# Cross-attention and FP4 feed-forward on one core: the setup rewritten, with the first query projection inside it and two quantisation steps of the weight pieces on GpSimd

### What is the reference?

```python
def xattn(h, ctx):                       # x: (2, 2048, 512), ctx: (2, 77, 512), 16 heads of 32
    q, k, v = h @ Wq.T + bq, ctx @ Wk.T + bk, ctx @ Wv.T + bv      # split into heads
    scores = q @ k.T / sqrt(32) + causal # position t sees context 0..t
    return softmax(scores) @ v @ Wo.T + bo

def fp4(x):                              # blocks of 16 along the last dimension
    scale = max(max(abs(block)) / 6, 1e-12)
    return round_to_grid(block / scale, [0, .5, 1, 1.5, 2, 3, 4, 6]) * scale

x = x + xattn(layernorm(x), ctx)
h = fp4(layernorm(x))
h = silu(h @ fp4(w_gate).T) * (h @ fp4(w_up).T)      # 1408 wide
x = x + fp4(h) @ fp4(w_down).T
```

### Which lines change?

- The setup's buffers now lie in the room of the gate and up weights `wguh` and `wgul`, and the four natural weights have a buffer each. Wk is loaded in two halves, Wq comes second, and Wv and Wo follow.
- The first tile's q projection, scores and exponentials are in the setup, ahead of the turning of Wv and Wo; the iterations start with 1. Piece 2 is transposed behind the q projection of tile 1.
- The values are placed in `vbd` by separate DMAs for each batch, with a semaphore each.
- The division of a piece by its block scale and the multiplication back (`divide`, `rescale`) are on GpSimd, in the setup and in all iterations; they were on VectorE. GpSimd's loop runs over iterations now, with row scale and bias add of tile `a + 2` behind piece `a + 2`.
- VectorE's and ScalarE's setup orders follow. The pieces' other steps stay on VectorE.

The diff, cut:

```diff
+ROW = 2 * FF
+KEPT = 3 * P
+ROOM = ROW - KEPT
+class Setup:
+    def __init__(self, nc):
+        with ExitStack() as sctx:
+            def row(*tiles):
+                sctx.enter_context(nc.sbuf_tensor(f"kept_{tiles[0][0]}", [P, KEPT], F32))
+                made = [sctx.enter_context(nc.sbuf_tensor(name, shape, F32)) for name, shape in tiles]
+                used = sum(int(np.prod(shape[1:])) for _, shape in tiles)
+                sctx.enter_context(nc.sbuf_tensor(f"left_{tiles[0][0]}", [P, ROOM - used], F32))
+                return made
+            self.w_nat = [row((f"w_nat{i}", [P, EC, E]))[0] for i in range(4)]
+            self.wkt, self.wvt = row(("wkt", [P, EC, E]))[0], row(("wvt", [P, EC, E]))[0]
+            self.cin, self.ctxT = row(("cin", [CTX, B, E]), ("ctxT", [P, EC, B, CTX]))
+            self.bv_all, self.bias_nat = row(("bv_all", [CTX, E]), ("bias_nat", [EC, 2, P]))
 class Shared:
 
 
     def __init__(self, ctx, nc):
         sb = lambda name, shape, dt=F32: ctx.enter_context(nc.sbuf_tensor(name, shape, dt))
+        self.setup = Setup(nc)
...
+            sps("under_q", [P, 512])
+            kp = sps("kp", [P, 2, 512])
+            sps("under_s", [P, 512])
             tp = sps("tp", [P, TP, E])
...
+        def run(eng, iteration, a):
...
+            def load_weight(i, w):
+                sp.dma_start(w_nat[i][:], w.rearrange("(c p) d -> p c d", p=P)).then_inc(w_loaded[i], 16)
+            for d, loaded in ((0, w_loaded[0]), (E // 2, w_loaded[4])):
+                sp.dma_start(w_nat[0][:, :, d:d + E // 2],
+                             Wk.rearrange("(c p) d -> p c d", p=P)[:, :, d:d + E // 2]).then_inc(loaded, 16)
+            sp.dma_start(cin[:], ctx_in.rearrange("b s d -> s b d")).then_inc(in_loaded, 16)
             for i, row in enumerate((bq, bk)):
                 sp.dma_start(bias_nat[:, i, :], row.rearrange("(c p) -> c p", p=P)).then_inc(in_loaded, 16)
-            sp.dma_start(cin[:], ctx_in.rearrange("b s d -> s b d")).then_inc(in_loaded, 16)
-
-            def load_weight(i, w):
-                if i >= 2:
-                    sp.wait_ge(wt_done, (i - 1) * EC)
-                sp.dma_start(w_nat[i % 2][:], w.rearrange("(c p) d -> p c d", p=P)).then_inc(w_loaded[i], 16)
-
-            load_weight(1, Wv)
-            for dst, row in ((bv_all, bv), (bo_all, bo)):
-                sp.dma_start(dst[:], row.rearrange("(a n) -> a n", a=1).to_broadcast(dst.shape)).then_inc(rows_loaded, 16)
+            load(0)
+            load_weight(1, Wq)
             load_piece(0)
-            load(0)
-            load_weight(2, Wq)
+            load(1)
+            load_weight(2, Wv)
+            sp.dma_start(bv_all[:], bv.rearrange("(a n) -> a n", a=1).to_broadcast(bv_all.shape)).then_inc(bv_loaded, 16)
+            sp.dma_start(bo_all[:], bo.rearrange("(a n) -> a n", a=1).to_broadcast(bo_all.shape)).then_inc(rows_loaded, 16)
             load_piece(1)
-            load(1)
             load_weight(3, Wo)
             for t in range(2, RING):
                 load(t)
             load_piece(2)
             load_piece(3)
 
-            sp.wait_ge(v_ready, B)
             sp.wait_ge(const_ready, 3)
             sp.wait_ge(zeroed, 2)
-            for c in range(PV_CHUNKS):
-                rows, h0, h1 = pv_chunk(c)
-                for h in range(h0, h1 + 1):
-                    lo, hi = max(h * CTX, c * P), min((h + 1) * CTX, c * P + rows)
-                    sp.dma_start(vbd[lo - c * P:hi - c * P, :, :, c, (h - h0) * VW:(h - h0 + 1) * VW],
-                                 vext[lo - h * CTX:hi - h * CTX, :, :, h, :]).then_inc(v_placed, 16)
+            for b in range(B):
+                sp.wait_ge(v_ready, b + 1)
+                for c in range(PV_CHUNKS):
+                    rows, h0, h1 = pv_chunk(c)
+                    for h in range(h0, h1 + 1):
+                        lo, hi = max(h * CTX, c * P), min((h + 1) * CTX, c * P + rows)
+                        sp.dma_start(vbd[lo - c * P:hi - c * P, b, :, c, (h - h0) * VW:(h - h0 + 1) * VW],
+                                     vext[lo - h * CTX:hi - h * CTX, b, :, h, :]).then_inc(v_placed[b], 16)
...
+            def add_bias(t):
                 pool.wait_ge(xn_ready, t + 1)
                 pool.tensor_tensor(xin[:, t % RING, :], xin[:, t % RING, :], bo_all[:], ALU.add).then_inc(xb_ready, 1)
+            def divide_piece(n):
+                wquant.divide(pool, n + 1, w_in[:, n % 2, :])
+            def rescale_piece(n):
+                if reached(n):
+                    pool.wait_ge(wT_done, n)
+                wquant.rescale(pool, n + 1, w_q[:]).then_inc(wq_ready, 1)
+            def iteration(a, n, down=None):
+                if piece(n):
+                    divide_piece(n)
+                    rescale_piece(n)
+                if valid(a + 2):
+                    row_scale(a + 2)
+                    add_bias(a + 2)
...
+            row_scale(0)
+            row_scale(1)
+            divide_piece(0)
+            rescale_piece(0)
+            divide_piece(1)
+            pool.wait_ge(rows_loaded, 16)
+            add_bias(0)
+            rescale_piece(1)
+            row_scale(2)
+            divide_piece(2)
+            add_bias(1)
+            add_bias(2)
+            rescale_piece(2)
+            run(pool, iteration, 1)
...
+            def lows_of(n):
+                return max(0, min(n - EC, EC)) + max(0, n - 3 * EC)
             def weight_transposed(i):
 
-                pe.wait_ge(w_loaded[i], 16)
                 for d in range(EC):
                     n = i * EC + d
+                    pe.wait_ge(w_loaded[4 if i == 0 and d >= EC // 2 else i], 16)
                     if n >= TP:
-
                         pe.wait_ge(wth_ready, n - TP + 1)
-                        if n - TP >= 2 * EC:
-                            pe.wait_ge(wtl_ready, n - TP - 2 * EC + 1)
+                        if reached(lows_of(n - TP + 1)):
+                            pe.wait_ge(wtl_ready, lows_of(n - TP + 1))
+                    if i == 3 and n % TP < 2:
+                        pe.wait_ge(v_ready, n % TP + 1)
...
+                if isinstance(n, int):
+                    pe.wait_ge(xnl_ready, (1, 2, 2)[n] if n < 3 else min(n, T))
+                    if n == 2:
+                        pe.wait_ge(wl_ready, 2)
...
+                    pe.wait_ge(v_placed[0], 16 * PLACED)
+                    pe.wait_ge(wth_ready, 4 * EC)
+                    pe.wait_ge(wtl_ready, 2 * EC)
+                elif isinstance(t, int) and t == 1:
+                    pe.wait_ge(v_placed[1], 16 * PLACED)
...
+                if isinstance(a, int) and a == 1:
+                    transpose_piece(2)
...
             weight_transposed(0)
             biases()
             weight_transposed(1)
+            transpose_xn(0)
             keys()
+            project_q(0)
+            weight_transposed(2)
+            transpose_q(0)
+            values(0)
             transpose_piece(0)
-            values(0)
-            transpose_xn(0)
+            scores(0)
+            transpose_xn(1)
             values(1)
             transpose_piece(1)
-            weight_transposed(2)
             weight_transposed(3)
-            run(pe, iteration)
+            run(pe, iteration, 1)
...
             weight_high(0)
             weight_high(1)
+            xn_high(0)
             wquant.shift(act, 1)
+            q_copy(0)
+            weight_high(2)
             piece_high(0, False)
             wquant.shift(act, 2)
-            xn_high(0)
+            xn_high(1)
+            exps(0)
             piece_high(1, False)
-            weight_high(2)
             weight_high(3)
-            run(act, iteration)
+            wquant.shift(act, 3)
+            piece_high(2, False)
+            run(act, iteration, 1)
...
-                    wquant.divide(dve, n + 1, w)
...
-                if piece(n):
-                    piece_quantised(n)
...
+            def piece_scales(n):
+                dve.wait_ge(piece_loaded, 16 * (n + 1))
+                wquant.block_max(dve, w_in[:, n % 2, :])
+                if reached(n):
+                    dve.wait_ge(wq_ready, n)
+                wquant.block_scale(dve, n + 1)
+                wquant.invert(dve, n + 1)
+                wquant.negate(dve, n + 1)
+            def piece_rounded(n):
+                wquant.make_magic(dve, n + 1)
+                wquant.add_magic(dve, n + 1)
+                wquant.take_magic(dve, n + 1)
+            dve.wait_ge(ident_ready, 1)
+            dve.tensor_copy(ident16[:], ident[:])
+            norm_stats(0)
             biases()
-            iteration(-2, 0)
-            iteration(-1, 1)
+            norm_apply(0)
+            weight_low(1)
+            xn_low(0)
+            norm_stats(1)
+            piece_scales(0)
+            keys()
+            norm_apply(1)
+            piece_rounded(0)
+            q_bias(0)
+            piece_scales(1)
             values(0)
+            piece_low(0, False)
```

(123 more changed lines are left out.)

### Where does the old version spend its time?

One profiled execution on the slowest core, in us unless ns is written; L12 is line 12 of the kernel. 1 busy time (PEld: TensorE's weight loads), 2 busy tenths in 40 slices (PEclk: granted clock), 3 DMA queues, 4 the chain that ended last, 5 costly groups with the idle time before them and its releaser, 6 DMA issues.

```text
span 1229.2 us, 21244 instructions
## 1 busy us (share of the span) xinstructions
PE 1193.4 (97%) x6994; PEld 1088.9 (89%) x6994; DVE 1010.7 (82%) x1771; ACT 469.4 (38%) x1141; POOL 105.5 (9%) x239
## 2 busy tenths in 40 slices
PE   6799999999999978899999999999999999999998
PEld 5688888888888868899999999999999999999997
DVE  6899999999999964788788878878878878877865
ACT  3465656556565632223223223222322322322321
POOL 2011111111111100000000000000000000000000
PEclk9899999999999989999999999999999999999999
DMA  6111112121232314433522432432342352253240
GB/s 238 20 52 66 62 51 77 51 78 52 97 117 85 120 62 196 73 55 66 96 54 54 100 62 54 96 65 54 85 76 54 66 95 54 55 100 60 54 89 27
DMA packets 91314, 94.33 MB, mean 77 GB/s; under 512 B 54396, under 2 KB 62764, under 8 KB 91155
## 3 DMA queue, kind: packets, MB, share of 16 engines
q1 hardware_dynamic: 91283, 93.95, 32.1%
HBM read 58.48 MB, written 23.94 MB: 67 GB/s over the span
## 4 chain that ended last, share of the span: by engine, by line
PE 59%; DVE 2%; issue 0%; ACT 0%; DVEq 0%; ACTq 0%
PE u_ps L171 7%; PE u_ps L173 6%; PE u_ps L172 6%; PE g_ps L171 6%; PE g_ps L173 6%; PE g_ps L172 6%; PE d_ps L1167 6%; PE d_ps L1169 6%; PE d_ps L1168 6%; PE xn_ps L285 1%; PE u_ps L1167 0%; PE u_ps L1169 0%; PE u_ps L1168 0%; DVE hquant_amax L116 0%; DVE hqf L1286 0%
## 5 line engine op out<-in xcount | busy, mean ns | idle before, releaser
L1272 DVE TENSOR_TENSOR hid<-u_ps,silu 128x352 f32<-128x352 f32 x128 | 66.7, 521 | 137.8 <-PE u_ps L173 137.5
L171 PE MATMUL g_ps<-wguh,xnh 128*128 128x352 f32 x512 | 168.5, 329 | 8.8 <-ACT silu L1206 3.8
L171 PE MATMUL u_ps<-wguh,xnh 128*128 128x352 f32 x512 | 169.0, 330 | 1.7 <-DVE hid L1272 1.7
L173 PE MATMUL g_ps<-wguh,xnl 128*128 128x352 f32 x512 | 166.0, 324 | 0.0
L173 PE MATMUL u_ps<-wguh,xnl 128*128 128x352 f32 x512 | 165.9, 324 | 0.0
L172 PE MATMUL u_ps<-wgul,xnh 128*128 128x352 f32 x512 | 165.9, 324 | 0.0
L172 PE MATMUL g_ps<-wgul,xnh 128*128 128x352 f32 x512 | 165.7, 324 | 0.0
L755 ACT ACTIVATE probs<-s_ps,nsmax 128x77 f32<-128x77 f32 x512 | 114.1, 374 | 119.7 <-DVE nsmax L839 119.7
L1206 ACT ACTIVATE silu<-g_ps 128x352 f32<-128x352 f32 x128 | 58.9, 460 | 221.5 <-PE g_ps L173 218.1
L1167 PE MATMUL d_ps<-wd,hqh 128*128 128x512 f32 x330 | 128.9, 391 | 0.0
L1169 PE MATMUL d_ps<-wd,hql 128*128 128x512 f32 x330 | 128.6, 390 | 0.0
(11 more groups left out here) (145 smaller groups left out, 2451.1 us busy)
## 6 DMA issues: line engine op xcount, KB each, us to landing
scale_wide<-st_dram SPq DMA_DIRECT2D x248, 88.0 KB, 3.9
xin<-in_x_dram SPq DMA_DIRECT2D x32, 256.0 KB, 2.8
x_dram<-x SPq DMA_DIRECT2D x32, 256.0 KB, 2.0
xin<-x_dram SPq DMA_DIRECT2D x32, 256.0 KB, 2.9
out_dram<-y SPq DMA_DIRECT2D x32, 256.0 KB, 2.0
wd_dram<-wd_out SPq DMA_DIRECT2D x11, 512.0 KB, 3.6
wd<-wd_dram SPq DMA_DIRECT2D x1, 5632.0 KB, 16.2
w_in<-in_L_ffn_w_gate_dram SPq DMA_DIRECT2D x11, 256.0 KB, 2.9
```

The costliest lines, as they stand in the source:

```text
L171: pe.matmul(out, lh, rh, start=(i == 0), stop=False)
L173: last = pe.matmul(out, ll, rh, start=False, stop=(i == n - 1))
L1272: dve.tensor_tensor(hid[:, c * GU_N:(c + 1) * GU_N], u_ps[:, c % 2, 0:GU_N], silu[:, c % 2, :], ALU.mult).then_inc(hid_ready, 1)
```

### How fast was the old version?

| | before |
|---|---|
| median of 3 executions | 1228.95 us (1228.74 to 1230.34) |
| the profiled execution | 1230.99 us |
| its span in the trace | 1229.2 us |
| TensorE matmul busy | 1193.4 us, 97% |
| VectorE busy | 1010.7 us, 82% |
| ScalarE busy | 469.4 us, 38% |
| GpSimd busy | 105.5 us, 9% |

### Faster or slower?

The edit hardly moved the run time (-0.39%).

| | before | changed |
|---|---|---|
| median of 8 executions each, same chips | 1228.84 us (1224.97 to 1230.34) | 1223.91 us (1222.55 to 1224.85) |
| ratio, 95% interval | | 0.9961 (0.9947 to 0.9974) |
| the profiled execution, its span | 1230.99, 1229.2 us | 1223.61, 1221.8 us |
| VectorE busy | 1010.7 us | 970.4 us |
| GpSimd busy | 105.5 us | 176.0 us |

The changed kernel is faster by 4.9 us, 0.4%.

The account below looks back on a forecast made before the run. The prediction took TensorE to bound the kernel nearly everywhere, with gaps only in the first 60 us. Waits -9.6, new waits +3.5 and clock -2.4 gave -8.5 us from 1228.95 us: 1220.5 us, range 1216.5 to 1226.5 us.

Parts of the forecast that it names:

- the main cause: Setup, first 60 us: the first q projection, scores and exponentials fill TensorE's gaps, 9.6 us idle from 20 to 60 us.
- GpSimd's part wins and loses nothing: Iterations: with two operations moved to GpSimd, the piece is ready at about 210.2 us, before TensorE takes it at 211.34 us.
- The feared case: Iterations: GpSimd needs twice as long with a broadcast scale, piece 1.5 us late in each of 30, 1265 us; slower 0.11.
- About 3.5 us come back as new waits: Setup: of TensorE's 9.6 us idle time, about 3.5 us return as waits for VectorE's chain before iteration 1.
- The chain named: Setup: VectorE's order before iteration 1, weight lows, then piece 2 with GpSimd's multiplication, which TensorE must wait for.
- The clock stays at 1.00, 2.4 us: Two middle stretches of 20 to 60 us, granted clock 0.83: at 1.00 their 14.2 us of work lose 2.4 us.
- The shift passes to the end whole: Behind the setup: the start's shift of -8.5 us reaches the kernel's end undiminished, as TensorE is full there.

### Why was the prediction right, and where its terms were off?

The forecast was 1220.5 us with a range of 1216.5 to 1226.5 us; measured were 1223.91 us, 4.9 us less than before. The direction, the range and the main cause (fewer waits of TensorE in the first 60 us) held; two terms of the sum, the new waits and the clock, did not, and one gain of 2.3 us was not in it. The range did not need that gain: with the old allocation the time was 1225.3 us.

**The main cause of the gain is the new setup: TensorE waits less in the first 60 us.** The first q projection, scores and exponentials run in gaps where TensorE waited before. Ahead of the q projection of tile 2 TensorE had waited 16.4 us, now 11.8 us, and that projection starts at 55.07 instead of 59.92 us. In four traces with the old setup the transpose of q of tile 5 stands at 102.3 to 103.4 us, in four with the new one at 97.6 to 98.2 us. With the new setup, but the division and multiplication of pieces 3 to 32 back on VectorE, the kernel took 1222.0 us beside 1229.8 us. With the whole change but the identity and constants allocated first, as before, it took 1225.32 us beside 1229.25 us, ratio 0.9966 (0.9949 to 0.9983). So the new setup is shown to gain, without the later pieces and without the addresses.

What inside the setup does it is not shown. Its order changed, and so did its buffers and loads, and seven divisions and multiplications that VectorE had ahead of its bias add for q of tile 1 went to GpSimd. Everything up to that bias add, before and then after (columns: stretch, length, TensorE matmul, weight load, VectorE, ScalarE, GpSimd busy, granted clock, DMA share, GB/s):

```profile
0.00:54.46 54.46, 38.67 (x203) 29.43 (x203) 40.06 (x76) 20.72 (x46) 11.03 (x24) 0.94 0.45 145
```

```profile
0.00:49.26 49.26, 38.15 (x203) 29.52 (x203) 35.45 (x68) 20.41 (x46) 18.08 (x30) 0.93 0.48 154
```

The bias add comes 5.2 us earlier, with 4.6 us less work on VectorE ahead of it and only 0.6 us less idle time. So VectorE's relief in the setup may be a good part of the gain. Against it speaks that the kernel before with the steps of pieces 2 to 32 on GpSimd, three of the seven among them, gained nothing (1230.1 us beside 1229.8 us). No run has the new order with these steps on VectorE.

**"GpSimd's part wins and loses nothing": right for the iterations, open for the setup.** The kernel before with the two quantisation steps of each later piece on GpSimd took 1230.1 us beside 1229.8 us, ratio 1.0004 (0.9994 to 1.0014). TensorE has no gap in those iterations, so VectorE's time was worth nothing there, and in the iteration looked at the piece is ready 1.06 us before TensorE takes it, where the forecast had 1.1 us. The feared case, GpSimd twice as slow with a broadcast operand, did not come: its operation takes 1.06 us, and the longest of the 66, a division in the setup, took 1.88 us.

**"About 3.5 us come back as new waits": too small.** From 20 us on the waits fell from 9.5 to 4.6 us (0.36, 1.80, 0.70, 0.62 and 1.15 us), so this term came out as 4.9 us of gain instead of 6.1 us. The chain named, VectorE's order up to piece 2, was the right one in the main: 3.0 us of the 4.6 us end with VectorE's results, 0.6 us with GpSimd's piece 2, and 1.1 us with ScalarE's copies, which the forecast did not name. When the second batch's values were taken from PSUM before the statistics and scales that stood ahead of them, TensorE's wait of 1.80 us went, and 3.04 us for VectorE's low part of Wo came instead; the time, 1224.0 us, did not move. The first q transpose came 16.4 us earlier and the second only 4.8 us. Most of the difference of 11.6 us is no loss: 9.9 us of TensorE's work (Wo, the values, pieces 0 and 1) now stand between the two, and only 1.7 us are longer idle time.

**"The clock stays at 1.00, 2.4 us": this step failed.** The half-rate stretches moved instead of going. The kernel before ran at a granted clock of 0.50 in 31.6 to 34.2 us, behind a wait of 2.88 us, and again for a part of 43.9 to 48.3 us. The changed kernel ran at 0.50 in 41.0 to 43.2 us, behind its waits at Wo, and for a part of 11.4 to 17.0 us, behind the wait for Wq. The rows, before and then after (the granted clock is the third number from the end, 0.50 is 1.2 GHz and 1.00 is 2.4 GHz):

```profile
31.60:34.20 2.60, 2.58 (x12) 2.43 (x13) 1.76 (x3) 1.20 (x2) 0.00 (x0) 0.50 0.18 26
43.90:48.30 4.40, 4.40 (x16) 3.07 (x17) 4.19 (x9) 1.05 (x5) 0.00 (x0) 0.61 0.22 60
```

```profile
11.40:17.00 5.60, 5.07 (x31) 4.76 (x32) 3.43 (x6) 2.77 (x5) 0.00 (x0) 0.70 1.03 360
41.00:43.20 2.20, 2.20 (x9) 1.81 (x8) 1.39 (x3) 1.11 (x2) 1.51 (x2) 0.50 0.17 25
```

TensorE's busy time ahead of the q projection of tile 2 is nearly the same, 43.4 and 43.1 us, so the clock gave back 0.3 us at most. Taking the clock's whole loss as gain assumed that no wait would be left that is followed by such a stretch.

**"The shift passes to the end whole": right through the attention, not behind it.** Between the two traces the transpose of q comes 4.17 us earlier at tile 5, 4.16 us at tiles 6 and 26 and 3.86 us at tile 31. Behind it two things came on top that the forecast did not have:

- The feed-forward loop became 2.3 us faster (680.25 to 677.95 us from the first to the last down projection) because the gate and up weights, the identity and the constants lie elsewhere. The kernel before with only their allocation swapped had 677.96 us, and the changed kernel with the old allocation 680.26 us.
- The passage from attention to feed-forward (from the last transpose of q to the first down projection) took from 84.3 to 89.3 us in two executions of the kernel before, at a mean granted clock of 1.00 and 0.92. In the four traces with the old setup it took 86.7 us in the mean, with the new one 87.6 us; so few traces don't show whether the new setup makes it longer. With 4.9 us at tile 5 (the means of the four traces each) the parts add up to 4.9 + 2.3 - 0.9 = 6.3 us by the traces, where the medians of many executions give 4.9 us, with an interval of 3.2 to 6.5 us. By medians the addresses are worth 1.7 us: with only the allocation swapped the kernel before took 1227.54 us beside 1229.25 us, ratio 0.9985 (0.9970 to 1.0001).

So the centre was 3.4 us too low. The forecast booked 1.2 us of waits and 2.1 to 2.4 us of clock too much, and did not foresee 2.3 us of addresses, which makes up for most of that. About 2 us are left. The passage may be 0.9 us of them; for the rest no cause is shown, and it is no larger than the interval leaves open.

It stays open by what mechanism the addresses act, and whether the weights' move or that of the identity and constants does it; neither was moved without the other.

### What carries over to other kernels?

When early work is moved into TensorE's gaps, count the gain at the first point where the pipeline is full again: of a q transpose that came 16.4 us earlier, 4.8 us were left one tile later, because 9.9 us of work had only changed places with it. Then walk the in-order queue of the engine that feeds TensorE: here VectorE's bias add for tile 1 came 5.2 us earlier, with 4.6 us less work and 0.6 us less idle time on VectorE ahead of it. Do not book a return of the clock unless the waits that stand ahead of its slow stretches are gone too: here stretches at 1.2 GHz stood behind the waits of 2.88 and 1.89 us before, and behind those of 1.65, 1.80 and 0.70 us after. And follow the same few points through both traces to the very end: here 2.3 us of the difference came from addresses, and two executions of one kernel differed by 5 us in one passage; neither has anything to do with the order that was changed.

### What did the runs show of the hardware?

- **Addresses alone change the rate of full TensorE work.** With the weights at the start of the memory, the feed-forward loop's iterations took 23.39 or 23.40 us each; with identity and constants ahead of them 23.47 us in the mean, some 25 matmuls of every third iteration stepping by 0.167 instead of 0.160 us, at a granted clock of 1.00 in both.
- **GpSimd's multiplication by a broadcast scale took 1.06 us** each of 33 times, where its addition of two full 128x512 operands takes 1.28 us; VectorE took 0.69 us.
- **VectorE's small operations can wait for GpSimd.** In the changed kernel's setup, VectorE's negation of six maxima took 0.65 us beside a GpSimd operation that ran from 32.72 to 33.78 us, and 0.17 us right behind it:

```profile
33.16 0.65 DVE L912 TENSOR_SCALAR nsmax<-smax 128x6 f32<-128x6 f32 x1
...
34.38 0.17 DVE L912 TENSOR_SCALAR nsmax<-smax 128x6 f32<-128x6 f32 x1
```

```profile
32.72 1.06 POOL L164 TENSOR_TENSOR w_q<-quant_z,quant_scale 128x512 f32<-128x512 f32 x1 [1.95 <-DVE quant_z L158]
```

It ended at 33.81 us, just behind GpSimd's. In the kernel before, none of the 96 negations took more than 0.17 us. The Trainium skill's page "SBUF — State Buffer", section "Who interferes with whom", says that VectorE in a two-port mode and GpSimd use one pair of ports that only one can hold, for a whole instruction, and that the second to come waits. The trace agrees as to who waited and how long; no view of it shows in which mode VectorE ran.
